# An attention and mixture-of-experts kernel: bias waits moved to their uses, one group's turned rows kept in DRAM, and three orders changed

### Which function is being tuned?

```python
def _L0_attn_ref(X, ln_w, ln_b, W_in, b_in, W_out, b_out):
    h = _layernorm(X, ln_w, ln_b)
    qkv = h @ W_in + b_in
    Q, K, V = jnp.split(qkv, 3, axis=-1)
    Q, K = _rope_half(Q), _rope_half(K)
    A = jnp.sum(_cos_sim(K) * V, axis=-2)
    return (A[:, None, :] * Q) @ W_out + b_out + X

def _L0_ffn_ref(x, gate_w, w1, b1, w2, b2, shared_w1, shared_b1, shared_w2, shared_b2):
    logits = xf @ gate_w
    top_logits, top_idx = jax.lax.top_k(logits, K)            # K = 2 of E = 8
    gates = jnp.sum(one_hot(top_idx, E) * softmax(top_logits)[..., None], axis=1)
    h = gelu(jnp.einsum('nd,edh->neh', xf, w1) + b1)
    out_e = jnp.einsum('neh,ehd->ned', h, w2) + b2
    routed = jnp.einsum('ne,ned->nd', gates, out_e)
    shared = gelu(xf @ shared_w1 + shared_b1) @ shared_w2 + shared_b2
    return routed + shared

x = L0_attn_X
x = x + _layernorm(_L0_attn_ref(_layernorm(x), ...))
x = x + _layernorm(_L0_ffn_ref(_layernorm(x), ...))
```

### Which lines change?

Five things are changed together.

- The wait for the biases: the first bias is counted with the early constants and waited for ahead of its first use; the second is waited for at the first `o_out`. The wait for the stores from `fo0` moves to the fourth `o_out`, which writes that memory.
- The turned rows of group 1 (`n_hi`, `n_lo`) are stored in DRAM in the second stage and loaded in halves during the experts; the last stage no longer loads and turns that group. Its first product is issued ahead of the last expert output, on other banks.
- The second weight of the shared layer and the loads of the sums are issued at other times.
- The second stage's step 1 ends with the first two `z_tile` of step 2, and in middle steps ScalarE runs all four `gelu` ahead of `norm_x2`.
- In the first stage `front_split` and `front_lo` of the next group stand ahead of the fourth tile's norm.

```diff
+    nt_dram = dram("turned_scratch", (2, P, KD * G))
...
-        tc = (bank[1], bank[0], bank[7], bank[2])
-        sc = bank[3:7]
+        tc = ((bank[7], bank[2], bank[5], bank[6]), (bank[1], bank[0], bank[7], bank[2]))
+        sc = (bank[0], bank[1], bank[3], bank[4])
...
@@ sync, second stage, in step s
+                if s == LATE[0] + 1:
+                    sp.wait_ge(t2_free, 2 + t2_use(LATE[0], KD - 1) + 1)
+                    for c, part in enumerate((n_hi, n_lo)):
+                        sp.dma_start(nt_dram[c], part[:, :, :].rearrange("p k t -> p (k t)").bitcast(F32)).then_inc(turned, 16)
@@ sync, experts
             sp.dma_start(b1b[:, :, :].rearrange("p e h -> p (e h)"), b1.rearrange("e h -> (e h)").partition_broadcast(P))\
-              .then_inc(bias_in, 16)
+              .then_inc(consts_in, 16)
...
-            load_n3(0)
-            sp.dma_start(c1_hi[:, :, :].rearrange("p k h -> p (k h)").bitcast(F32), ws_dram[0, 0]).then_inc(n3c_in[0], 16)
+            sp.wait_ge(turned, 32)
+            sp.dma_start(nc_hi[0][:, :, :].rearrange("p k t -> p (k t)").bitcast(F32), nt_dram[0]).then_inc(turned, 16)
+            sp.dma_start(c1_hi[:, :, :].rearrange("p k h -> p (k h)").bitcast(F32), ws_dram[0, 0]).then_inc(turned, 16)
...
                 if i == NT:
                     sp.wait_ge(oe_full, NT)
+                if i in (NT, NT + 4):
+                    c = (i - NT) // 4 * 2
+                    sp.dma_start(nc_lo[0][:, c:c + 2, :].rearrange("p k t -> p (k t)").bitcast(F32), nt_dram[1, :, c * G:(c + 2) * G])\
+                      .then_inc(c_in[0], 16)
+                if i in (NT + 2, NT + 6):
+                    c = (i - NT) // 4 * 2
+                    sp.dma_start(c1_lo[:, c:c + 2, :].rearrange("p k h -> p (k h)").bitcast(F32), ws_dram[0, 1, :, c * SH:(c + 2) * SH])\
+                      .then_inc(c_in[0], 16)
+                if i == NRT - E:
+                    sp.wait_ge(oe_full, NRT - E)
                     load_n3(1)
-                    sp.dma_start(c1_lo[:, :, :].rearrange("p k h -> p (k h)").bitcast(F32), ws_dram[0, 1]).then_inc(c_in[0], 16)
+                if i == NRT - E + 2:
+                    sp.dma_start(c2_raw[:, :, :], sw2.rearrange("(k p) d -> p k d", p=P)).then_inc(c_in[1], 16)
...
-            for g in EARLY[:2] + LATE[:1] + EARLY[2:] + LATE[1:2]:
+            load_f(EARLY[0])
+            load_f(LATE[0])
+            sp.wait_ge(c_split, KS)
+            for g in EARLY[1:]:
                 load_f(g)
-            sp.wait_ge(c_split, KS)
+            sp.wait_ge(tc_full, KD)
+            load_f(LATE[1])
             load_f(LATE[2])
@@ scalar, first stage
                 for j in range(GT):
+                    if j == GT - 1 and g + 1 < NG:
+                        front_split(g + 1, (g + 1) % 2, (0, 1))
                     norm_k(g, j)
...
                 if g + 1 < NG:
-                    front_split(g + 1, (g + 1) % 2, (0, 1))
                     bias_q(g, (0,))
@@ scalar, second stage
-                now = KS - 1 if 1 < s < NG - 1 else KS - 2
+                now = KS if 1 < s < NG - 1 else KS - 2
@@ vector, second stage
-                if s != 1:
+                if s not in (1, 2):
                     z_tile(s, 0)
-                z_tile(s, 1)
+                if s != 2:
+                    z_tile(s, 1)
...
                     x2_shift(s)
+                    z_starts(s + 1)
                     fills(1)
                     top2(s - 1)
+                    z_tile(s + 1, 0)
                     fills(2)
-                    z_starts(s + 1)
+                    z_tile(s + 1, 1)
                     fills(3)
@@ vector, experts
             def o_out(i, u, e):
...
+                if i == 0:
+                    dve.wait_ge(bias_in, 16)
+                if i == NRO - 1:
+                    dve.wait_ge(f_stored[0], 16 * f_buf_uses[0])
...
-            dve.wait_ge(f_stored[0], 16 * f_buf_uses[0])
-            dve.wait_ge(bias_in, 32)
             x_lo_part(0, 0)
             x_lo_part(1, 1)
+            dve.wait_ge(consts_in, 48)
@@ gpsimd, first stage
                 accumulate(g, 1)
+                if g + 1 < NG:
+                    front_lo(g + 1, (0, 1))
                 rnorm(g, 3)
                 accumulate(g, 2)
                 if g + 1 < NG:
-                    front_lo(g + 1, (0, 1))
+                    front_lo(g + 1, (2, 3))
                 accumulate(g, 3)
-                if g + 1 < NG:
-                    front_lo(g + 1, (2, 3))
@@ tensor, last experts and the last stage
-                else:
-                    pe.wait_ge(n3c_in[0], 32)
-                    pe.wait_ge(xt_free, PRE)
-                    late_turn_part(0, 0)
                 h_of(i, u, e)
-                if i == PRE:
-                    late_turn_part(0, 1)
                 o_of(i - 1, 1 - u, e_before)
-            pe.wait_ge(th_free, 2 + PRE)
-            late_turn_part(0, 2)
             h_turn(PRE, PRE % 2)
-            o_of(PRE, PRE % 2, e)
-            late_turn_part(0, 3)
...
+            pe.wait_ge(xt_free, PRE + 1)
+            pe.wait_ge(turned, 64)
+            pe.wait_ge(c_in[0], 64)
+            late_h_part(0, 0, False)
+            o_of(PRE, PRE % 2, e)
...
                 if i == 0:
-                    for m in range(KS):
-                        if m == 2:
-                            pe.wait_ge(oe_free, 2 + NRT - 1)
+                    late_h_part(0, 0, True)
+                    late_h_part(0, 1, False)
+                    late_h_part(0, 1, True)
+                    pe.wait_ge(hc_free, NRT - 1)
+                    pe.wait_ge(th_free, 2 + NRT - 1)
+                    pe.wait_ge(oe_free, 2 + NRT - 1)
+                    late_turn(1)
+                    for m in range(2, KS):
                         late_h_part(i, m, False)
-                    late_turn(1)
-                    pe.wait_ge(c_in[0], 16)
-                    for m in range(KS):
                         late_h_part(i, m, True)
```

More of the change, by code:

```diff
@@ L212, in sandwich_kernel @@
         f = [at(f"f{g}", kb_, [P, GT, D]) for g, kb_ in enumerate((64, 104, 16, 24, 32, 40, 48, 56))]
-        n3c = [at(f"n3c{i}", kb_, [P, GT, D]) for i, kb_ in enumerate((128, 0, 72))]
-        nc_hi, nc_lo = ([at(f"{n}{i}", kb_, [P, KD, G], F32R) for i, kb_ in enumerate(kbs)] for n, kbs in (("nc_hi", (80, 164)), ("nc_lo", (88, 96))))
+        n3c = [None, at("n3c1", 8 * LATE[1], [P, GT, D]), at("n3c2", 72, [P, GT, D])]
+        nc_hi, nc_lo = ([at(f"{n}{i}", kb_, [P, KD, G], F32R) for i, kb_ in enumerate(kbs)] for n, kbs in (("nc_hi", (128, 164, 80)), ("nc_lo", (0, 96, 88))))
         c1_hi, c1_lo = at("c1_hi", 136, [P, KD, SH], F32R), at("c1_lo", 8, [P, KD, SH], F32R)
@@ L221, in sandwich_kernel @@
         x2c = {g: at(f"x2c{g}", kb_, [P, GT, D]) for g, kb_ in zip(ADDED + LATE[-1:], (128, 136))}
-        c2_raw = at("c2_raw", 8 * LATE[-1], [P, KS, D])
+        c2_raw = at("c2_raw", 8 * EARLY[1], [P, KS, D])
         fst, fmv = at("fst", 192.125, [P, NT, 6]), at("fmv", 193, [P, NT, 2])
@@ L358, in sandwich_kernel @@
         n3c_in, f_in = [sem(f"n3c_in{i}") for i in range(len(LATE))], [sem(f"f_in{g}") for g in range(NG)]
+        turned = n3c_in[0]
         tc_full, tc_free, nc_hi_done = sem("tc_full"), sem("tc_free"), sem("nc_hi_done")
@@ L586, in _ @@
                     sp.wait_ge(oe_full, NT)
+                if i in (NT, NT + 4):
[8 more added lines that the diff above has]
+                    sp.wait_ge(oe_full, NRT - E)
                     load_n3(1)
-                    sp.dma_start(c1_lo[:, :, :].rearrange("p k h -> p (k h)").bitcast(F32), ws_dram[0, 1]).then_inc(c_in[0], 16)
+                if i == NRT - E + 2:
+                    sp.dma_start(c2_raw[:, :, :], sw2.rearrange("(k p) d -> p k d", p=P)).then_inc(c_in[1], 16)
             def load_x2(g):
                 sp.dma_start(x2c[g][:, :, :], out_groups[g]).then_inc(n3c_in[ADDED.index(g)] if g in ADDED else f_in[g], 16)
-            for g in EARLY[:2] + LATE[:1] + EARLY[2:] + LATE[1:2]:
+            load_f(EARLY[0])
+            load_f(LATE[0])
+            sp.wait_ge(c_split, KS)
+            for g in EARLY[1:]:
                 load_f(g)
-            sp.wait_ge(c_split, KS)
+            sp.wait_ge(tc_full, KD)
+            load_f(LATE[1])
             load_f(LATE[2])
-            sp.wait_ge(tc_full, KD * len(LATE))
+            sp.wait_ge(tc_full, KD * (len(LATE) - 1))
             for g in ADDED:
@@ L723, in n_hi_parts @@
                     act.wait_ge(t2_full, n + 1)
+                    if g == LATE[0] + 1 and k == 0:
+                        act.wait_ge(turned, 32)
                     act.activation(n_hi[:, k, :], tp[n % 2][:, :], ACT.Copy).then_inc(n_hi_done, 1)
@@ L816, in nc_hi_part @@
             def nc_hi_part(i, k):
[L817 to L820, removed]
+                act.wait_ge(tc_full, KD * (i - 1) + k + 1)
+                act.activation(nc_hi[i][:, k, :], tc[i - 1][k][:, :], ACT.Copy).then_inc(nc_hi_done, 1)
```

(48 more changed lines are left out.)

### Where does the old version spend its time?

One profiled execution on the slowest core, in us unless ns is written; L12 is line 12 of the kernel. 1 busy time (PEld: TensorE's weight loads), 2 busy tenths in 40 slices (PEclk: granted clock), 3 DMA queues, 4 the chain that ended last, 5 costly groups with the idle time before them and its releaser, 6 DMA issues.

```text
span 935.8 us, 14771 instructions
## 1 busy us (share of the span) xinstructions
PE 864.9 (92%) x4526; PEld 725.8 (78%) x4526; DVE 659.8 (71%) x1400; ACT 434.8 (46%) x827; POOL 397.1 (42%) x321
## 2 busy tenths in 40 slices
PE   4999999999999898999999986799999999998985
PEld 3788787788888687878787765788888888886864
DVE  6877887977959966678777573466666566664877
ACT  5334445445252250332424262466666566664564
POOL 1556656557454000000001001468677577762175
PEclk9999999999999998999999987899999999999998
DMA  8338878878658893757524895489779789887999
GB/s 311 114 111 293 313 257 305 304 261 310 240 201 325 348 393 144 263 205 258 212 106 172 321 359 158 91 217 164 137 150 173 186 145 167 148 134 177 362 194 212
DMA packets 87690, 209.16 MB, mean 224 GB/s; under 512 B 11496, under 2 KB 19944, under 8 KB 82496
## 3 DMA queue, kind: packets, MB, share of 16 engines
q1 hardware_dynamic: 62656, 162.42, 47.9%
q0 software_dynamic: 19360, 43.60, 25.8%
q10 hardware_dynamic: 5600, 2.20, 1.1%
HBM read 117.18 MB, written 91.01 MB: 222 GB/s over the span
## 4 chain that ended last, share of the span: by engine, by line
PE 44%; DVE 10%; issue 7%; ACT 6%; DMA 4%; POOL 2%; DVEq 0%; POOLq 0%; ACTq 0%; SPq 0%
PE bank L1857 3%; PE bank L1855 3%; DMA f_scratch<-ro,dst 3%; PE bank L1856 3%; PE bank L1615 3%; PE bank L1842 3%; PE bank L1616 3%; PE bank L1872 3%; PE bank L1617 3%; PE bank L1874 3%; PE bank L1873 3%; PE bank L1762 2%; PE bank L1763 2%; PE bank L1764 2%; PE bank L1610 2%
## 5 line engine op out<-in xcount | busy, mean ns | idle before, releaser
L1559 POOL DMA_INDIRECT f_scratch<-ro,dst x71 | 112.5, 1584 | 57.4 <-issue 22.9
L1551 POOL DMA_INDIRECT xr<-n_scratch,ids x71 | 70.1, 988 | 83.8 <-DVE ids L1314 40.1
L1353 DVE TENSOR_TENSOR ro<-bank,b2b 128x512 f32<-128x512 f32 x71 | 49.1, 692 | 70.4 <-PE bank L1874 52.4
L1615 PE MATMUL bank<-wkv_hi,h_hi 128*128 128x512 f32 x248 | 97.3, 392 | 0.0
L1855 PE MATMUL bank<-we,x_hi 128*128 x284 | 86.4, 304 | 11.7 <-DVE x_lo L1333 11.7
L1617 PE MATMUL bank<-wkv_hi,h_lo 128*128 128x512 f32 x248 | 96.6, 390 | 0.0
L1616 PE MATMUL bank<-wkv_lo,h_hi 128*128 128x512 f32 x248 | 96.6, 389 | 0.0
L633 ACT ACTIVATE sq<-kb 128x512 f32<-128x512 f32 x32 | 20.3, 633 | 134.7 <-DVE kb L942 134.7
L1857 PE MATMUL bank<-we,x_lo 128*128 x284 | 80.7, 284 | 0.0
L1856 PE MATMUL bank<-we,x_hi 128*128 x284 | 80.6, 284 | 0.0
L1855 PEld LDWEIGHTS bank<-we,x_hi 128*128 128x128 f32 x284 | 54.2, 191 | 11.9 <-issue 11.9
(11 more groups left out here) (237 smaller groups left out, 2522.2 us busy)
## 6 DMA issues: line engine op xcount, KB each, us to landing
xg<-in_X SPq DMA_DIRECT2D x15, 1024.0 KB, 7.5
we<-expert_scratch SPq DMA_DIRECT2D x6, 2048.0 KB, 13.2
w_lo<-in_w SPq DMA_DIRECT2D x16, 512.0 KB, 5.5
expert_scratch<-w_hi SPq DMA_DIRECT2D x16, 512.0 KB, 2.8
expert_scratch<-w_lo SPq DMA_DIRECT2D x16, 512.0 KB, 4.2
q_scratch<-qh SPq DMA_DIRECT2D x8, 1024.0 KB, 3.9
q_scratch<-qb SPq DMA_DIRECT2D x8, 1024.0 KB, 6.0
q_hi<-q_scratch SPq DMA_DIRECT2D x8, 1024.0 KB, 4.9
```

The costliest lines, as they stand in the source:

```text
L1551: pool.indirect_dma_start(xr[u][:, :], None, n3_dram, bass.IndirectOffsetOnAxis(ids[:, i:i + 1], 0)).then_inc(row_in[u], 16)
L1559: pool.indirect_dma_start(f_dram, bass.IndirectOffsetOnAxis(dst[:, i:i + 1], 0), ro[i % NRO][:, :], None, compute_op=ALU.add).then_inc(r_s ...
L1615: pe.matmul(dst, hi(k), w_hi(k), start=(k == 0), stop=False)
```

### What were the times without the change?

| | |
|---|---|
| time, median of 3 runs | 933.66 us (932.86 to 937.05) |
| the profiled execution's own time | 937.58 us |
| its span in the profile | 935.8 us |
| TensorE busy | 864.9 us, 92% |
| VectorE busy | 659.8 us, 71% |
| ScalarE busy | 434.8 us, 46% |
| GpSimd busy | 397.1 us, 42% |
| mean granted TensorE clock | 0.977 of full speed |
| TensorE busy from 560 to 620 us | 44.4 of 60 us, clock 0.83 |
| TensorE busy from 840 to 860 us | 17.2 of 20 us, clock 1.00 |
| TensorE busy from 860 to 890 us | 28.3 of 30 us, clock 1.00 |
| TensorE busy from 890 us to the end | 33.3 of 46 us, clock 0.93 |

### What was expected?

The prediction took TensorE, busy for 92% of the span, as the bound, with gains from closed pauses and columns taken off it. Its terms, 9.5 + 4 + 2 + 3 = 18.5 us, gave 915 us, range 908 to 925.

### What happened to the run time?

Run time went down by 2.4%.

The changed kernel takes 912.01 us, the median of 4 runs (909.9 to 913.61), against 934.62 us before in the same comparison: a ratio of 0.9755, 95% interval 0.9723 to 0.9787, or 22.6 us less. The profiled execution took 913.61 us, the longest of the four; its span is 24.0 us shorter than the one before.

The account below looks back on a forecast made before the run.

Parts of the forecast that it names:

- The experts' start: Before the first expert product: with waits at the uses, the second tile's output product starts near 589 us, not 598.85; 9.5 us saved.
- The emptied outputs of step 2: Second stage, third step: outputs emptied a step earlier give back TensorE's 3.8 us wait for n_lo and a little clock; 4 us.
- The new 2 MB store has most of a step to land: Store of the turned rows in the second stage: has most of a step to land; no cost put in the sum.
- The end: Last stage: 16 turns leave TensorE, 1.75 us; the shared layer's first product covers the last expert output's split; together 3 us.
- The first stage: Waits for hb, 5.1 us in all: 2 us taken back, since the fourth tile's norm now stands behind the splits.
- the strongest way to no gain: First seven groups: fourth Square delayed 2.5 us each, 17.7 in all, nothing back at the end; about 938 us; within half a per cent 0.04.

### Why the total came out and several of its terms did not

The forecast was 915 us, as a sum of four gains of 9.5, 4, 2 and 3 us. Measured were 912.0 us against 934.6, ratio 0.9755 (0.9723 to 0.9787). The cause was forecast rightly: TensorE is the bound, and the time fell because pauses of TensorE closed in every stage, 20 us of the 24 us by which the profiled span fell; TensorE's own busy time fell by 4.4 us. The total came out near the sum because one term was too large, three were too small, one gain was missing and one cost was put at nothing. That these nearly cancel is luck. The sizes given below add up to about 22 of the 24 us; the rest lies in two stretches, the end of the second stage and the middle of the experts, where no term was put.

*The experts' start, put at 9.5 us with "all on the path, as TensorE is dense from there on": this step failed.* VectorE's wait for the second bias and the last stores did go, and the pause of 11.7 us ahead of the first expert product shrank to 1.1. Of 11.8 us gained up to the first tile the second bias took 1.1, as forecast in kind (tiles 1 and 2 lay 4.62 us apart instead of 3.48), and the 10.7 that were left there are a little above the forecast. But GpSimd had a wait for the same stores ahead of all its later gathers, hidden until then behind VectorE's. It stood idle for 13.46 us, tile 4's rows came late, and tiles 2 and 3 lay 8.42 us apart instead of 3.48. So 6.0 of the 11.8 us were returned by the fourth tile, and 5.8 reached it. With GpSimd's wait moved to the first scatter the kernel took 904.9 us, ratio 0.9654 (0.9634 to 0.9673), and 5.5 us were gained between the first and the fourth tile: the cause is shown. With VectorE's waits put back the kernel took 917.1 us, and its fourth tile came 6.0 us later, counted from the copy of the last shared output, which agrees. The Trainium skill says this of the engine's order, in "PSUM — Partial Sum Buffer", section "Engine vs sequencer instructions": the queues of ScalarE, VectorE and GpSimd are strictly first in, first out. The trace agrees: a gather that needed nothing of the stores stood 13.46 us behind the wait for them.

*The emptied outputs of step 2, put at 4 us: right mechanism, size too small.* The fourth output of that step comes 6.6 us earlier. With the first two outputs emptied in that step again, the fourth comes 6.2 us later, TensorE waits 3.8 us again, the granted clock of the 20 us around the wait is 0.91 instead of 1.00, and the kernel takes 917.3 us. The forecast counted the 3.8 us but next to nothing for the slower work behind them.

*The order of the gelu in the middle steps: not in the sum at all.* It brings 1.67 us in each of two steps, 3.3 us, as the fourth gelu moves into a gap of 3.9 us in which ScalarE waited for VectorE. With the fourth gelu put back behind the normalised rows, the time from the last output of such a step to the first of the next is 20.92 us instead of 19.25 both times, and the kernel takes 918.1 us.

*"The new 2 MB store has most of a step to land", so no cost: this step failed.* The store had the time itself, but the four shared outputs' stores behind it did not: they landed in 6.5 us instead of 2.8 (medians), VectorE waited 3.3 us for a buffer, and the next step began 3.5 us late. With the turned rows left out, that wait is gone, and the kernel takes 917.4 us, 2.9 us slower by the ratios, as the gain at the end goes with them. The Trainium skill's page "DMA: Bandwidth & Descriptors", section "Issuing engines are not separate DMA queues", has DMAs started by the scalar, sync or gpsimd engine run on the same 16 DMA engines and interleave there. The trace agrees on the interleaving: a 1 MB load issued on the same queue just ahead of the 2 MB also slowed, from 6.9 to 8.8 us. Whether another issuing engine would have spared the stores was not tried.

*The end, put at 3 us: it is 5.3 us* from the second last tile to the end. The forecast counted 1.75 us for the turns that leave TensorE and the rest for the split that the last expert output waits for. TensorE's busy time there fell by 1.9 us, and its wait for that split, 1.3 us, is gone: about the 3 us. Not counted were its waits for that group's low parts, 1.5 us, also gone, and for the shared layer's gelu, 2.5 us that became 1.4; a wait for outputs to be emptied rose by 0.7. These were read from the list of waits and not undone one by one. With the turned rows and the moved loads left out that stretch is 5.4 us longer. The store and this gain are one part of the change, so keeping the turned rows nets only about 2 us.

*The first stage, put at 2 us because the fourth tile's norm would now stand behind the splits: it is 4.5 us.* The norm did come later, by about 2.1 us against its neighbours in each of the first seven groups, but TensorE did not wait for it: its waits for the split fell from 5.1 to 0.2 us, and new there is only 1.0 us of waits for the queries. So the strongest way to no gain, which had this delay passed on to TensorE, did not come about. With the old order put back the kernel takes 917.1 us and that stage ends 4.5 us later.

One point stays open. With the old order of the first stage, and with the outputs of step 2 emptied late again, the kernel is 5.1 and 6.5 us behind at the last attention output of the second stage, 4.9 and 5.1 at the fourth expert tile, 3.2 and 3.9 at the second last, and 3.0 and 2.9 at the end. The delay shrinks in several stretches, and in each of them kernels of the same code differ by as much: from 235.4 to 238.8 us between the fourth tile and the second last, and from 86.5 to 89.4 us from there to the end. So it is not settled whether the experts and the last stage take some of a delay back; the timed medians, 4.4 and 4.7 us slower, each uncertain by about 3 us, do not settle it either.

### What carries over to other kernels?

When a wait that stood alone on the path is moved to its use, look for every other engine that waits for the same event, and for what stands behind that wait in its own list: the second wait was hidden only because the first was longer. A transfer with plenty of time of its own can still delay the short stores issued behind it, so ask what the next engine waits for on that queue. A gain is best read stretch by stretch, as the start of the same instruction in both traces; here the sum of the terms nearly agreed while single terms were off by 2 to 4 us.

### What did the runs show of the hardware that was not expected?

2 MB of stores put ahead of 256 KB stores lengthened those from 2.8 to 6.5 us (medians; 4.5 to 7.0 in the six kernels that have the 2 MB), and a 1 MB load issued ahead of both from 6.9 to 8.8 us. Around a pause of TensorE of 3.8 us the mean granted clock of 20 us was 0.91, and the stage lost 6.2 us in all. The expert tiles keep a step of about 3.48 us whenever nothing disturbs them, in every one of these kernels.
